# Softmax sums from exponentials added in pairs on GpSimd, in three of eight attention groups

**Trace summary.** How to read it: one execution, slowest core, us unless ns; L and a number is a source line. 1 busy time by engine, 2 the same in 40 slices (tenths; PEclk the granted TensorE clock), 3 DMA queues, 4 the chain that set the end, 5 groups by cost and what they waited for, 6 DMA issues and landing times.

```text
span 484.0 us, 6161 instructions; the slowest of 8 cores (479.2 to 484.0 us)
## 1 busy us (share of the span) xinstructions
PE 446.7 (92%) x2267; PEld 297.6 (61%) x2267; DVE 277.0 (57%) x359; ACT 200.2 (41%) x328; POOL 119.6 (25%) x119
## 2 busy tenths in 40 slices
PE   2879999999997999999999897989999789999996
PEld 0657663333465888888758674434336468888874
DVE  1267846757565954633545768786765266514225
ACT  1361135567526533423274234565673464102000
POOL 4230005113222500200137689642422100000000
PEclk9979999999999999999989989799999999999999
DMA  7778912536306193142052052366432624300002
GB/s 207 240 223 230 207 54 65 131 80 186 130 17 246 27 283 132 40 171 87 1 195 88 1 130 52 82 146 203 91 93 84 180 82 149 111 1 0 1 0 87
DMA packets 30806, 54.86 MB, mean 113 GB/s; under 512 B 3685, under 2 KB 4965, under 8 KB 30778
## 3 DMA queue, kind: packets, MB, share of 16 engines
q1 hardware_dynamic: 29770, 54.40, 39.5%
q10 hardware_dynamic: 1008, 0.08, 0.2%
HBM read 40.71 MB, written 1.05 MB: 86 GB/s over the span
## 4 chain that ended last, share of the span: by engine, by line
PE 67%; issue 14%; DVE 7%; ACT 4%; POOL 4%; POOLq 3%; DVEq 1%; ACTq 0%
PE psum L618 9%; PE psum L619 9%; PE psum L620 8%; PE psum L780 6%; PE psum L770 5%; PE psum L788 5%; PE psum L752 4%; DVE row_max L1119 3%; PE psum L644 3%; PE psum L646 3%; PE psum L645 3%; POOL sinv L1184 2%; PE psum L690 2%; PE psum L803 2%; PE psum L804 2%
## 5 line engine op out<-in xcount | busy, mean ns | idle before, releaser
L1119 DVE TENSOR_REDUCE row_max<-psum 128x2 f32<-128x1024 f32 x64 | 75.0, 1216 | 19.5 <-PE psum L752 19.5
L963 ACT ACTIVATE probs<-psum 128x512 f32<-128x512 f32 x128 | 66.1, 605 | 38.7 <-PE psum L770 38.7
L618 PE MATMUL psum<-h_high,w_high 128*128 128x512 f32 (+1 forms) x176 | 69.8, 397 | 3.0 <-DVE h_low L1095 3.0
L619 PE MATMUL psum<-h_low,w_high 128*128 128x512 f32 (+1 forms) x176 | 68.7, 390 | 0.0
L620 PE MATMUL psum<-h_high,w_low 128*128 128x512 f32 (+1 forms) x176 | 68.7, 390 | 0.0
L644 PE MATMUL psum<-stacks,qk 128*128 128x512 f32 (+1 forms) x108 | 42.4, 392 | 0.2 <-DVE stacks L476 0.2
L646 PE MATMUL psum<-stacks,qk 128*128 128x512 f32 (+1 forms) x108 | 42.1, 389 | 0.0
L645 PE MATMUL psum<-stacks,qk 128*128 128x512 f32 (+1 forms) x108 | 42.1, 389 | 0.0
L618 PEld LDWEIGHTS psum<-h_high,w_high 128*128 128x128 f32 (+1 forms) x176 | 32.7, 186 | 12.9 <-issue 4.0
L770 PE MATMUL psum<-stacks 98*128 98x512 f32 x128 | 40.2, 433 | 0.3 <-DVE row_max L1119 0.2
L770 PEld LDWEIGHTS psum<-stacks 98*128 98x128 f32 x128 | 22.1, 192 | 24.9 <-issue 14.8
(11 more groups left out here) (141 smaller groups left out, 737.9 us busy)
## 6 DMA issues: line engine op xcount, KB each, us to landing
raw<-in_mod SPq DMA_DIRECT2D x12, 1024.0 KB, 5.2
stacks<-qk SPq DMA_DIRECT2D x96, 128.0 KB, 2.4
raw<-in_a SPq DMA_DIRECT2D x6, 1024.0 KB, 6.7
raw<-in_down SPq DMA_DIRECT2D x6, 1024.0 KB, 6.5
raw<-in_qk SPq DMA_DIRECT2D x3, 1024.0 KB, 11.1
raw<-in_v SPq DMA_DIRECT2D x2, 1024.0 KB, 6.9
raw<-in_proj SPq DMA_DIRECT2D x2, 1024.0 KB, 7.9
raw<-in_g SPq DMA_DIRECT2D x2, 1024.0 KB, 5.2
```

The lines of the kernel that those rows point to most:

```text
L618: pe.matmul(target, sh, mh, start=(i == 0), stop=False)
L619: pe.matmul(target, sh, ml, start=False, stop=False)
L963: act.activation(probs[:, kt % 2, h, :], bank[b], ACT.Exp, scale=SCALE).then_inc(*exped.post((l, g, kt, h)))
L1119: dve.tensor_reduce(row_max[:, g % 2, heads, qt], psum[:, b:b + 2, :], AX.X, ALU.max).then_inc(*max_read.post((l, g, qt, pair)))
```

**Old kernel.**

| | us |
|---|---|
| time, median of 3 runs (lowest to highest) | 486.48 (485.99 to 486.6) |
| profiled execution, its own time | 486.05 |
| span of its slowest core (core 0), which the profile shows | 484.0 |
| spans of the eight cores | 479.2 to 484.0 |
| granted TensorE clock, mean of a core | 0.974 to 0.985 |
| TensorE matmuls busy | 446.7 (92%) |
| VectorE busy | 277.0 (57%) |
| ScalarE busy | 200.2 (41%) |
| GpSimd busy | 119.6 (25%) |
| matmuls on the chain that ended last | 67% of the span |

**Reference program.**

```python
attn = softmax(einsum("bhqd,bhkd->bhqk", q, k) * scale, axis=-1)
o = einsum("bhqk,bhkd->bhqd", attn, v)      # then @ w_proj, gate, residual
x = x + gate_msa * (o @ w_proj + b_proj)
```

**Modification.** In groups (layer 0, g 0), (layer 0, g 1) and (layer 1, g 1) GpSimd adds the exponentials of key tile 1 to those of key tile 0, and those of tile 3 to those of tile 2, once the values product has read the tile written over. TensorE then sums only tiles 0 and 2, behind a wait for the add. The sum of tile 2 stands in the group that follows: after the values of tile 0 where that group adds in pairs too, and after the values of tile 1 where it doesn't. In the latter case that group's own sums of tiles 0, 1 and 2 stand together at key tile 3. The exponentials get four buffers (`parts`) instead of two; the two new ones lie over memory of `qk` that the loop no longer reads. The first exponential of a key tile waits for all readers of the same buffer in the group before. The steps `inverse` and `scale` move to later key tiles in the groups that follow. In layer 1 the step `("bias", 2)`, in which GpSimd adds the gated bias to x, moves from key tile 3 of group 1 to key tile 3 of group 0.

```diff
@@ -120,6 +120,13 @@
 DOWNS = [p for p in PIECES if p[0] in ("down", "rest")]
 
 
+ADDING = ((0, 0), (0, 1), (1, 1))
+IN_PAIRS = ((0, 0, 1, "pool"), (2, 2, 3, "pool"))
+
+ADDS = {(l, g): IN_PAIRS if (l, g) in ADDING else () for l in range(2) for g in range(NG)}
+SUMMED = {x: (0, 2) if ADDS[x] else (0, 1, 2, 3) for x in ADDS}
+
+
 def schedule():
 
 
@@ -205,8 +212,8 @@
                      (0, 3): [maximum(2, 1)], (1, 0): [pair(2, 2, 1)], (1, 1): [pair(2, 3, 1)], (1, 2): [pair(3, 0, 0)],
                      (1, 3): [maximum(3, 1)], (2, 0): [pair(3, 2, 1)], (2, 1): [pair(3, 3, 1)], (2, 2): [("rows", l, 3, 0)]}
             proj_high = [("high", ("proj", 1, 0), c) for c in range(DC)]
-            extras = {(1, 3): [("bias", 2)], (0, 0): proj_high[0:1], (0, 1): proj_high[1:2], (0, 2): [("stack", l, 2)],
-                      (0, 3): proj_high[2:4] + [("split", ("proj", 1, 0), "parts", "pool")],
+            extras = {(0, 0): proj_high[0:1], (0, 1): proj_high[1:2], (0, 2): [("stack", l, 2)],
+                      (0, 3): proj_high[2:4] + [("bias", 2), ("split", ("proj", 1, 0), "parts", "pool")],
                       (1, 2): [("load", NAT_PIECE)], (2, 0): [("stack", l, 3)],
                       (2, 3): [("split", ("a", 1, 0), "dve", "dve")], (3, 0): [("split", ("g", 1, 0), "dve", "dve")]}
 
@@ -221,13 +228,28 @@
                 if (g, kt) in ((0, 0), (0, 1)):
                     s += [("occupy", 3, S_BANK)]
                 if kt or g:
-                    s += [("values", *before), ("sums", *before)]
+                    s += [("values", *before)]
+                now, then = bool(ADDS[l, g]), bool(g and ADDS[l, g - 1])
+                late = then and not now
+                if g and kt == 0 and not then or kt and not now and not late:
+                    s += [("sums", *before)]
+                if then and kt == 1 + late:
+                    s += [("sums", l, g - 1, 2)]
+                if kt == 3 and now:
+                    s += [("sums", l, g, 0)]
+                if kt == 3 and late:
+                    s += [("sums", l, g, i) for i in range(3)]
                 s += ahead[early:]
                 if g:
-                    s += [[("o_copy", l, g - 1), ("inverse", l, g - 1)], [("scale", l, g - 1)],
-                          [], [("o_split", l, g - 1)]][kt]
+                    turn, scaled = (("inverse", l, g - 1), then + late), (("scale", l, g - 1), 1 + then)
+                    s += [("o_copy", l, g - 1)] * (kt == 0) + [x for x, i in (turn, scaled) if i == kt]
+                    s += [("o_split", l, g - 1)] * (kt == 3)
+                if kt == 1:
+                    s += [("add", l, g, *x) for x in ADDS[l, g] if x[2] == kt]
+                if kt == 3:
+                    s += [("add", l, g, *x) for x in ADDS[l, g] if x[2] == kt]
                 s += extras.get((g, kt), [])
-        s += [("values", l, NG - 1, TT - 1), ("sums", l, NG - 1, TT - 1), ("o_copy", l, NG - 1)]
+        s += [("values", l, NG - 1, TT - 1), ("sums", l, NG - 1, 3), ("o_copy", l, NG - 1)]
         s += [("inverse", l, NG - 1), ("scale", l, NG - 1), ("o_split", l, NG - 1)]
 
         s += tail(2 * l, [("proj", l, 0, 0, DC - 1), ("proj", l, 1, 0, DC - 1), ("proj", l, 0, DC - 1, DC),
@@ -330,6 +352,8 @@
 
         x = sb("x", [P, TT, D])
         h_high, h_low = sb("h_high", [P, DC, N], F32R), sb("h_low", [P, DC, N], F32R)
+        with nc.sbuf_tensor("more_parts", [P, 2, GH, N], F32) as more_parts:
+            pass
         qk = sb("qk", [P, NG, 4, N], F32R)
         qk_high, qk_low = qk[:, :, 1:3, :], qk[:, :, 0:4:3, :]
         probs = sb("probs", [P, 2, GH, N])
@@ -337,6 +361,7 @@
         full = sb("full", [P, 2, N])
         gate, gated_bias = sb("gate", [P, 2, D]), sb("gated_bias", [P, D])
 
+        parts = [probs[:, 0, :, :], probs[:, 1, :, :], more_parts[:, 0, :, :], more_parts[:, 1, :, :]]
         xn = probs[:, 1, :, :]
         fulls = [probs[:, 0, c, :] for c in range(DC)]
         qk_nat = [probs[:, 0, :, :], raw[:, NAT_SLOT, :].rearrange("p (t n) -> p t n", t=TT)]
@@ -398,6 +423,7 @@
         sums_turned = signal("sums_turned")
         o_ready = {"dve": signal("o_ready_dve"), "pool": signal("o_ready_pool")}
         o_scaled = {"dve": signal("o_scaled_dve"), "pool": signal("o_scaled_pool")}
+        added = {"pool": signal("added_pool")}
         acc_read, hid_ready, gated = signal("acc_read"), signal("hid_ready"), signal("gated")
         x_done = signal("x_done")
         sum_ready, reduced, trig_ready = signal("sum_ready"), signal("reduced"), signal("trig_ready")
@@ -487,6 +513,34 @@
         def o_engine(g):
 
             return "dve" if g == NG - 1 else "pool"
+
+        def adder(l, g, out):
+
+            return next(x[3] for x in ADDS[l, g] if x[0] == out)
+
+        def add(engine, l, g, out, a, b, who):
+
+            made = [x for x in ADDS[l, g] if x[2] < b and x[0] == a]
+            engine.wait_ge(*valued.at((l, g, out)))
+            for i in range(2):
+                heads = slice(2 * i, 2 * i + 2)
+                engine.wait_ge(*exped.at((l, g, b, 2 * i + 1)))
+                if made:
+                    if made[0][3] == who:
+                        engine.drain()
+                    else:
+                        engine.wait_ge(*added[made[0][3]].at((l, g, a, i)))
+                engine.tensor_tensor(parts[out][:, heads, :], parts[a][:, heads, :], parts[b][:, heads, :], ALU.add
+                                     ).then_inc(*added[who].post((l, g, out, i)))
+
+        def wait_part_read(engine, l, g, kt):
+
+            engine.wait_ge(*valued.at((l, g, kt)))
+            if kt in SUMMED[l, g]:
+                engine.wait_ge(*summed.at((l, g, kt)))
+            readers = [x for x in ADDS[l, g] if kt in x[0:3]]
+            if readers:
+                engine.wait_ge(*added[readers[-1][3]].at((l, g, readers[-1][0], 1)))
 
         def o_before(l, g):
 
@@ -777,16 +831,18 @@
                     pe.wait_ge(*exped.at((l, g, kt, GH - 1)))
                     for h in range(GH):
                         dims = slice((GH * g + h) * HD, (GH * g + h + 1) * HD)
-                        mm = pe.matmul(bank[O_BANK][HD * h:HD * (h + 1), :], values[:, kt, dims], probs[:, kt % 2, h, :],
+                        mm = pe.matmul(bank[O_BANK][HD * h:HD * (h + 1), :], values[:, kt, dims], parts[kt][:, h, :],
                                        start=(kt == 0), stop=(kt == TT - 1))
                     mm.then_inc(*valued.post((l, g, kt)))
                 elif kind == "sums":
                     l, g, kt = step[1:]
-                    if kt == 0:
+                    if kt == SUMMED[l, g][0]:
                         banks.claim(pe, S_BANK, sums_turned, (l, g))
+                    if kt in [x[0] for x in ADDS[l, g]]:
+                        pe.wait_ge(*added[adder(l, g, kt)].at((l, g, kt, 1)))
                     for h in range(GH):
-                        mm = pe.matmul(bank[S_BANK][HD * h:HD * (h + 1), :], ones[:], probs[:, kt % 2, h, :],
-                                       start=(kt == 0), stop=(kt == TT - 1))
+                        mm = pe.matmul(bank[S_BANK][HD * h:HD * (h + 1), :], ones[:], parts[kt][:, h, :],
+                                       start=(kt == SUMMED[l, g][0]), stop=(kt == SUMMED[l, g][-1]))
                     mm.then_inc(*summed.post((l, g, kt)))
                 elif kind == "proj":
                     l, t, c0, c1 = step[1:]
@@ -956,11 +1012,11 @@
                     l, g, kt, h, b = step[1:]
                     act.wait_ge(*scored.at((l, g, kt, h)))
 
-                    if kt >= 2:
-                        act.wait_ge(*summed.at((l, g, kt - 2)))
-                    elif g:
-                        act.wait_ge(*summed.at((l, g - 1, kt + 2)))
-                    act.activation(probs[:, kt % 2, h, :], bank[b], ACT.Exp, scale=SCALE
+                    if h == 0 and g:
+                        wait_part_read(act, l, g - 1, kt)
+                    if h == 0 and (g, kt) == (0, 3):
+                        act.wait_ge(*stacked[1].at((l, 1, 2, GH - 1)))
+                    act.activation(parts[kt][:, h, :], bank[b], ACT.Exp, scale=SCALE
                                    ).then_inc(*exped.post((l, g, kt, h)))
                 elif kind == "o_copy":
                     l, g = step[1:]
@@ -1130,7 +1186,7 @@
                     if o_before(l, g):
                         engine, key = o_before(l, g)
                         dve.wait_ge(*o_ready[engine].at(key))
-                    dve.wait_ge(*summed.at((l, g, TT - 1)))
+                    dve.wait_ge(*summed.at((l, g, SUMMED[l, g][-1])))
                     dve.transpose(full[:, 0, :], bank[S_BANK]).then_inc(*sums_turned.post((l, g)))
                     dve.drain()
                     dve.reciprocal(sum_inverse[:], full[:, 0, 0:N:HD])
@@ -1264,6 +1320,8 @@
                     for t in range(TT):
                         pool.tensor_tensor(x[:, t, :], x[:, t, :], gated_bias[:], ALU.add)
```

(2 more changed lines are left out.)

**Effect.** The changed kernel takes 489.26 us (median of 12 runs, 486.69 to 490.72) against 486.54 us before (12 runs beside it). The profiled execution took 486.69 us, the shortest of the 12; its slowest core spans 484.9 us, and all eight lie between 483.0 and 484.9 us (479.2 to 484.0 before).

The account below looks back on a forecast made before the run. TensorE was taken to bound both attention loops. Sums saved, late-sum losses, contention and a late first sum made -5.7 + 2.0 + 0.9 + 0.3 = -2.5 us net, so 483.7 us, range 481.2 to 486.4.

Parts of the forecast that it names:

- this costs nothing: Moving the biases, in which GpSimd adds the gated bias to x, was claimed to cost nothing, as GpSimd is idle there.
- a row of just such a meeting: Profile row for layer 0's weight split: a GpSimd pass took 2.88 us instead of 1.28 beside a VectorE subtraction.
- 5.2 to 6.3 us of sums: TensorE's softmax sums in the three changed groups: two of four tiles go, 6 x 0.86 to 1.05 us less work.
- 1 us lost in the group that follows: Key tile 2's exponentials wait for the late sum; TensorE has only 1.1 us of scores meanwhile: about 1 us lost, twice.
- 0.9 us of contention: Layer 0's second add meets VectorE's weight split, ends late, holds sum and exponentials by 0 to 1.5 us; counted as 0.9.
- 0.3 us for a late first sum: The first sum comes late by 0.4 us at most, as the bias holds GpSimd until 79.6 us; counted as 0.3.
- TensorE loses about 1 us in group 2: Layer 1's case of the late-sum loss: tile 2's exponentials wait to overwrite their buffer, about 1 us lost.
- strongest way to the other side: Both late adds run at 2.88 us a pass, hold late sums and exponentials 3 us each: 487.8 us; slower given 0.09.

**Why the prediction was wrong.**

**The main cause, which the prediction left out.** The change also moves a step in which GpSimd adds the gated bias to x, from group 1 of layer 1's attention to group 0. The prediction said that this costs nothing, as GpSimd is idle there. GpSimd is idle, but VectorE is not: in that stretch it rotates q and k, on the path to TensorE's next work. With the bias beside it, the last two rotation passes took 1.62 and 1.59 us instead of 0.69. TensorE waited 2.01 us instead of 0.32 for the result, and soon after worked at half its clock, 0.50 in the records, for some 6 us. In all, layer 1's first group became 3.8 us longer. Put alone into the kernel before, the move of the bias made it 493.4 us instead of 486.3, ratio 1.0127; taken out of the changed kernel, it brought the time from 489.3 down to 486.7 us. With the same bias in the same group, but some 11 us later, when the rotation was over, the time was 486.3 us. So the meeting of the two engines is the cause.

How its price of 3.8 us splits differs by core: on five cores the wait is about 1.7 us longer (2.01 less 0.32 on one of them), and the other 2.1 us lie in the stretch behind it where the clock is at 0.50; on the other three the wait itself is 3.1 to 3.6 us. With idle work of 1.75 us for TensorE in the wait, the clock stayed at 1.00 right behind it on all eight cores, and there the late rotation alone put TensorE back by 1.8 us on one core and by 2.9 us on another; the kernel's time didn't clearly change (489.0 us). So the price is the late rotation and, on top of it, a low clock that hangs on the wait.

The Trainium skill, SBUF — State Buffer, section "Who interferes with whom", says that a VectorE instruction with two SBUF inputs and a GpSimd instruction that reads SBUF contend for a shared read port, and that the one that issues second waits for the other. This case's traces agree that both lengthen: the rotation passes and the bias adds both have two SBUF inputs; VectorE's pass went from 0.69 to 1.6 us, and the two GpSimd adds of the same size beside it took 1.53 and 1.72 us, where those behind it took 1.28 us. Row maxima, which read PSUM, kept their 1.2 us beside GpSimd's adds of exponentials. The prediction used a row of just such a meeting (a GpSimd pass of 2.88 us instead of 1.28 beside a VectorE subtraction), and counted it for the adds and VectorE's weight split alone, not for the bias.

**What the change takes away: right.** Forecast were 5.2 to 6.3 us of sums; they fell by 6.0 us, from 33.6 to 27.6.

**Layer 0: the size came near, one term was wrong.** Layer 0's share of the forecast sum was about 1.6 us: 3.8 us of sums, less 1 us lost in the group that follows, 0.9 us of contention and 0.3 us for a late first sum. The loop is 1.8 us shorter. The contention was not there: on core 0 the add ended 0.1 us before VectorE's split began, and on every core its two halves took 2.4 us each, as elsewhere. Against that, four sums at 0.86 us are only 3.4 us, and the group that follows lost 1.2 us instead of 1: it is 2.9 us longer, of which two sums moved into it are 1.7 us. So that the sum came near is in part luck. With adds in layer 0 alone the median core was 2.05 us shorter than before.

**Layer 1's add: mechanism right, size wrong.** In group 1 of layer 1 too the exponentials are added, and the sum of key tile 2 stands late, in group 2. The forecast was that TensorE loses about 1 us in group 2, as the exponentials of tile 2 wait for the late sum, and that the add wins 0.9 us net. The wait is there, 0.85 us. But the next four scores took 1.97 us instead of 1.2 as well: each had to wait for one of the delayed exponentials to free its bank, at a granted clock of 1.00. That cost 1.8 us in all: with the bias back and the late sum one key tile earlier, layer 1's attention went from 66.0 to 64.2 us. Up to group 2 the layer won 2.9 us, where four sums fewer are 3.4 us at 0.86 us each. Net, with the bias back, it is 0.8 us longer than before (66.0 us for 65.2), instead of 0.9 us shorter.

**The sum.** So the forecast would have missed without the bias too. With the bias where it was, the median core is 0.75 us shorter, not 2.5 us; the missing 1.75 us are about the 1.7 us of layer 1's add. The time (486.7 for 486.3 us, ratio 0.9998 with an interval of 0.9976 to 1.0021) doesn't move. The prediction's strongest way to the other side, late adds at the contended pace, didn't come: an add of a pair of key tiles took 4.7 us, in both layers and on all eight cores.

**What stays open.** The move of the bias lengthened a core's median span by 6.0 us alone and by 4.05 us within the change, where layer 1's first group shows 3.7 and 3.8 us. In the profile of the move alone the rest lies in low-clock stretches of four of the eight cores, which cost 1.6 us later in layer 1's attention and 2.2 us behind it. What decides them wasn't tested. Nor was it shown that a core's win becomes one of the kernel: with adds in layer 0 alone, the one execution that can be compared took 487.0 us, above the 484.2 to 486.1 us of the kernel before on that chip.

**What to carry to other kernels.**

An engine with idle time is not free as long as it shares something with an engine on the critical path. Before work is moved to GpSimd or along it, look at what VectorE does in just that window: here passes with two SBUF inputs stretched by more than double, reductions from PSUM didn't. And look at the granted clock behind a wait of TensorE before it is priced: behind the wait of 2.01 us it fell to 0.50 and another 2.1 us went, behind the one of 0.85 us it stayed at 1.00, and what was slow there was slow for want of a bank.

A buffer that waits for a deferred read stalls its writer, not only its reader: look for the first write behind the deferred step, and put the deferred step ahead of it if its input is ready by then. In layer 1 that won 1.8 us; in layer 0, where the add ended 0.9 us after the sum's new place, it lost 1.2 us.

**What the runs showed of the hardware that was not expected.**

The clock of TensorE is granted core by core. In the profile of the kernel with the bias moved alone, four cores lost 0.4 to 0.5 us of work behind layer 1's loop, and four lost 6 us there. With the bias in group 0 behind the split, layer 1's loop took from 66.2 to 71.5 us on eight cores that do the same work. With the late sum one key tile earlier the two loops were 0.6 us shorter together, but seven cores were 2.2 us longer behind them. So a shorter loop can come with a longer stretch behind it, and the slowest of eight cores can hide a win of 1 us on the median core.
